# Scale, bias and gelu of the FFN's hidden tiles: from a VectorE pass plus one wide ScalarE pass to four ScalarE passes from PSUM

### What is the reference?

```python
def attention(tokens):                       # norm, then q, k, v = x @ W
    q, k = unit(q) * (q_gamma + 1) * 8, unit(k) * (k_gamma + 1) * 8
    sim = tanh((q @ k.T) / 50) * 50 / 8
    return (softmax(sim) @ v) @ Wo
def ffn(x):                                  # alpha = mean(abs(w), axis=1), 1 per row
    h = einsum('bsd,hd->bsh', x, alpha1 * sign(w1)) + b1
    h = gelu(h, approximate=False)
    return einsum('bsh,dh->bsd', h, alpha2 * sign(w2)) + b2
x = x + attention(layernorm(x))
x = x + ffn(layernorm(x))
```

### What was edited?

In the iterations, and in the tail after the last of them, the four h tiles are no longer taken by VectorE. ScalarE reads each from its PSUM bank and does scale, bias and gelu in one instruction of 128x512, which also frees the bank. TensorE's wait ahead of "y" is now for the four banks. The jobs of slots 6 and 7 are reordered: "v" 6 moves up into slot 6, the pair's values product "pv" 5 goes ahead of the h jobs, and h 3 moves into slot 7, behind the scores of pair 7. ScalarE does all four h tiles one after the other, between the exp of pair 6 and the tanh of pair 7.

```diff
-SCORES_AFTER, VALUES_AT, DENOMINATORS_BEFORE = 0, 3, 5
+SCORES_AFTER, DENOMINATORS_BEFORE = 0, 5
...
-    [(PREP, "v", 5), (FIN, "h", 0), (FIN, "h", 1), (NORM, "pv", 5), (FIN, "h", 2), (FIN, "h", 3)],
-    [(PREP, "v", 6), (PREP, "v", 7), None, (NORM, "pv", 6), (FIN, "y", 0), (FIN, "ty", 0)],
+    [(PREP, "v", 5), (PREP, "v", 6), (NORM, "pv", 5), (FIN, "h", 0), (FIN, "h", 1), (FIN, "h", 2)],
+    [None, (FIN, "h", 3), (PREP, "v", 7), (NORM, "pv", 6), (FIN, "y", 0), (FIN, "ty", 0)],
...
-LN1_POWER_AT, LN2_POWER_AT, GELU_AFTER = 3, 4, 6
-BY_SCALAR = ("qk", "v")
+LN1_POWER_AT, LN2_POWER_AT = 3, 4
+BY_SCALAR = ("qk", "v", "h")
...
-            def gelu(n, last_h):
-
-                taken(act, last_h)
-                nc.scalar.activation(hid[:, :, :], hid[:, :, :], ACT.Gelu).then_inc(gelu_done, 1)
+            def gelu(job, i):
+
+                act.wait_ge(work_full, job.number + 1)
+                nc.scalar.activation(hid[:, i, :], work[:, job.bank, :], ACT.Gelu, bias=b1_sb[:, i:i + 1],
+                                     scale=alpha1[:, i:i + 1]).then_inc(work_taken[job.bank], 1)
...
+                            if kind == "h":
+                                gelu(job_of(g, kind, i, prep, fin), i)
+                            elif kind in BY_SCALAR:
...
                 for j in range(PAIRS):
-                    takes(j, [0])
+                    gelus_first = j == PAIRS - 1
+                    takes(j, [0, 1] if gelus_first else [0])
                     tanh(j, 0)
-                    takes(j, [1])
+                    takes(j, [] if gelus_first else [1])
                     tanh(j, 1)
                     takes(j, [2])
                     exp(j, 0)
-                    takes(j, [VALUES_AT])
                     exp(j, 1)
-                    takes(j, [4, 5])
-                    if fin and j == GELU_AFTER:
-                        gelu(g - 1, job_of(g, "h", HT - 1, prep, fin))
+                    takes(j, [3, 4, 5])
 
             def last():
-                gelu(GROUPS - 1, last_job("h", HT - 1))
+                for i in range(HT):
+                    gelu(last_job("h", i), i)
...
                 elif kind == "y":
-                    pe.wait_ge(gelu_done, group + 1)
+                    for t in range(HT):
+                        taken(pe, find("h", t))
...
-                elif kind == "h":
-                    last = nc.vector.tensor_scalar(hid[:, i, :], bank, alpha1[:, i:i + 1], b1_sb[:, i:i + 1],
-                                                   ALU.mult, ALU.add)
...
                 for kind, i in LAST:
-                    if kind == "pv":
+                    if kind in ("pv", "h"):
                         continue
```

More of the change, by code:

```diff
@@ L296, in build @@
         x1_normed = sem("x1_normed")
-        gelu_done = sem("gelu_done")
         powers_ready = sem("powers_ready")
@@ L564, in takes @@
                         for kind_of, kind, i in slot_jobs(slot, prep, fin)[place]:
-                            if kind in BY_SCALAR:
+                            if kind == "h":
+                                gelu(job_of(g, kind, i, prep, fin), i)
+                            elif kind in BY_SCALAR:
                                 take(job_of(g, kind, i, prep, fin), kind, i, b if kind_of == NORM else 1 - b, g + 1)
```

### What does the profiler show before the change?

One profiled execution on the slowest core, in us unless ns is written; L12 is line 12 of the kernel. 1 busy time (PEld: TensorE's weight loads), 2 busy tenths in 40 slices (PEclk: granted clock), 3 DMA queues, 4 the chain that ended last, 5 costly groups with the idle time before them and its releaser, 6 DMA issues.

```text
span 1330.3 us, 20253 instructions
## 1 busy us (share of the span) xinstructions
PE 1184.8 (89%) x7560; PEld 575.7 (43%) x7560; DVE 733.2 (55%) x1001; ACT 901.4 (68%) x1203; POOL 480.1 (36%) x551
## 2 busy tenths in 40 slices
PE   6889989899998998989899998989999898997765
PEld 1444444444444444444444444444444444444431
DVE  5565565556456556555656654565655556463533
ACT  6777667686776678677677766668786666865340
POOL 0252525343243433424243342524325253333310
PEclk9999999999999999999999999999999999998887
DMA  3416134260523426152351614426161342605220
GB/s 111 112 33 164 52 97 111 56 168 17 152 71 95 113 56 152 33 137 76 83 136 47 161 33 111 97 67 157 30 163 46 101 107 63 153 23 137 72 71 17
DMA packets 78446, 122.43 MB, mean 92 GB/s; under 512 B 7952, under 2 KB 34576, under 8 KB 78352
## 3 DMA queue, kind: packets, MB, share of 16 engines
q1 hardware_dynamic: 77536, 120.36, 35.3%
q10 hardware_dynamic: 816, 0.80, 0.2%
HBM read 111.95 MB, written 9.18 MB: 91 GB/s over the span
## 4 chain that ended last, share of the span: by engine, by line
PE 59%; DVE 22%; DMA 9%; issue 4%; ACT 3%; SPq 1%; POOL 1%; DVEq 0%; ACTq 0%; POOLq 0%
PE score L693 13%; PE work L651 11%; PE work L631 9%; PE work L612 8%; DMA dens<-den_rows 7%; PE work L636 5%; PE work L675 5%; DVE o_sb L873 4%; DVE units L865 4%; PE work L642 3%; PE den_ps L706 3%; DVE newton L835 2%; DVE hid L901 2%; DVE rnorm L820 1%; DVE newton L833 1%
## 5 line engine op out<-in xcount | busy, mean ns | idle before, releaser
L478 POOL TENSOR_TENSOR key_sums<-probs 128x512 f32<-128x512 f32 x256 | 356.4, 1413 | 653.7 <-ACT probs L578 652.6
L573 ACT ACTIVATE probs<-score 128x1024 f32<-128x1024 f32 x256 | 262.6, 1034 | 140.6 <-PE score L693 140.6
L693 PE MATMUL score<-units 64*128 64x256 f32 x2048 | 276.4, 413 | 26.1 <-DVE units L865 26.1
L578 ACT ACTIVATE probs<-probs 128x1024 f32<-128x1024 f32 x256 | 258.8, 1075 | 0.2
L651 PE MATMUL work<-probs,v_sb 128*64 128x256 f32 x2048 | 250.5, 387 | 1.9 <-ACT v_sb L537 1.9
L693 PEld LDWEIGHTS score<-units 64*128 64x128 f32 x2048 | 201.5, 201 | 107.1 <-issue 54.6
L893 DVE COPY o_sb<-work 128x512 f32<-128x512 f32 x128 | 88.3, 690 | 261.7 <-PE work L651 261.7
L524 ACT ACTIVATE squares<-work 128x512 f32<-128x512 f32 x256 | 156.4, 611 | 47.5 <-PE work L631 46.7
L865 DVE TENSOR_TENSOR units<-raw,norms 128x1024 f32<-128x1024 f32 x128 | 181.5, 1419 | 12.0 <-DMA norms<-norm_rows 11.9
L651 PEld LDWEIGHTS work<-probs,v_sb 128*64 128x64 f32 x2048 | 136.2, 137 | 117.1 <-issue 58.2
L537 ACT ACTIVATE v_sb<-work 128x512 f32<-128x512 f32 x128 | 76.2, 613 | 112.2 <-PE work L636 112.1
(11 more groups left out here) (90 smaller groups left out, 1146.1 us busy)
## 6 DMA issues: line engine op xcount, KB each, us to landing
norms<-norm_rows SPq DMA_DIRECT2D x256, 256.0 KB, 5.0
dens<-den_rows SPq DMA_DIRECT2D x128, 256.0 KB, 4.4
norm_rows<-rnorm SPq DMA_DIRECT2D x17, 256.0 KB, 2.0
x_in<-in_tokens_dram SPq DMA_DIRECT2D x16, 256.0 KB, 3.6
residual<-in_tokens_dram SPq DMA_DIRECT2D x16, 256.0 KB, 2.9
out_dram<-out_sb SPq DMA_DIRECT2D x16, 256.0 KB, 2.3
probs<-in_Wkv_dram SPq DMA_DIRECT2D x2, 512.0 KB, 7.1
den_rows<-rden SPq DMA_DIRECT2D x64, 8.0 KB
```

The lines of the kernel that those rows point to most:

```text
L478: nc.gpsimd.tensor_tensor(key_sums[b][:, s, :, :], tiles[:, :, 0, :], tiles[:, :, 1, :], ALU.add)\
L573: nc.scalar.activation(probs[j % 2][s][:, :], score[:, s, :], ACT.Tanh, scale=1.0 / SOFTCLAMP).then_inc(scores_taken, 1)
L578: nc.scalar.activation(probs[j % 2][s][:, :], probs[j % 2][s][:, :], ACT.Exp, scale=SOFTCLAMP * DH ** -0.5).then_inc(probs_ready, 1)
L693: mm = nc.tensor.matmul(score[:, s, c:c + SEQ], keys, units[j % 2][own, 0, s * SEQ:(s + 1) * SEQ], start=True, stop=True)
```

### How fast was the old version?

| What | Value |
|---|---|
| Median of three runs | 1327.76 us |
| The profiled execution: its own time, its span | 1332.06 us, 1330.3 us |
| Busy: TensorE (PE), ScalarE (ACT), VectorE (DVE), GpSimd (POOL) | 89%, 68%, 55%, 36% |
| Shares of the chain that ended last | PE 59%, DVE 22%, DMA 9%, issue 4%, ACT 3% |
| Granted TensorE clock, mean (1.0 is full speed) | 0.962 |
| 15.40 us around slot 6 of one iteration (631.00 to 646.40 us): busy PE, DVE, ACT; clock | 12.34, 12.93, 9.85 us; 0.95 |
| 12.70 us around its slot 7 (646.40 to 659.10): the same | 10.81, 3.95, 8.00 us; 0.93 |
| 7.90 us after it (659.10 to 667.00, slot 0 of the next): the same | 7.88, 4.29, 6.12 us; 1.00 |

### What happened to the run time?

The kernel now needs 4.1% less time.

The kernel after the change takes 1274.19 us (median of four runs, 1273.51 to 1276.35), beside 1328.07 us before (1327.1 to 1331.33) on the same chip: a ratio of 0.9587, with a 95% interval of 0.9573 to 0.9601. That is 54 us less. The profiled execution spans 1271.7 us, at a mean granted clock of 0.977.

What follows compares the result with a forecast made beforehand. The prediction took TensorE waiting for VectorE in slots 6 and 7 to bound the kernel: 4.6 us an iteration less 0.8 of new waits, 3.8 in each of 14, plus 2 us of tail, gave 1275 us, range 1261 to 1297.

Steps and rivals of the forecast that it cites:

- The forecast of 3.8 us an iteration: Net gain claimed for slots 6 and 7 in each of 14 full iterations, 53 us in all.
- TensorE waits for VectorE's takes, 3.1 us an iteration.: Slots 6 and 7: TensorE waits 1.2 us ahead of h 2 and h 3, 1.9 us ahead of v 6.
- pv 5's copy, forecast to free its bank 2 us earlier: Slot 6: with pv 5 ahead of the h tiles, its bank comes free about 2 us earlier.
- The low clock behind these waits costs 1.5 us an iteration.: After the waits, low clock costs 0.9 us in the scores of pair 7 and 0.6 us in v 6.
- New waits for banks that the gelus free, 0.8 us an iteration.: Slot 7: h 3 and v 7 now wait for gelu-freed banks, estimated at 0.8 us an iteration.
- ScalarE has room for four gelus.: Slots 6 and 7: four gelus of about 0.7 us replace one of 1.91 us and fit ScalarE's idle time.
- The tail gains 2 us.: Tail after the iterations: gelus overlap the h products, gaining some 2 us.
- The strongest way to the other side, the clock staying low through slot 7.: Gaps behind the table load slow v 7, pv 6 and y: 6 us an iteration, about 1360 us; slower: chance 0.04.

### Why was the prediction right, and which terms were off?

Predicted were 1275 us (1261 to 1297); measured, 1274.2 us. The main cause of the gain: before the change VectorE gave PSUM banks back too late around slot 6, because the copy of pv 5 and the h takes stood among Newton steps (its passes that make the norms of q and k for the next group) in its program order, and TensorE stood still for them. Moving only the Newton steps behind those takes, with the old job order and the old gelu, cut the stretch from the turn of x2 (the transposes just ahead of slot 6) to the turn of y (those at the end of slot 7) from 22.17 to 17.63 us an iteration (1328.7 to 1298.8 us in all). Putting only pv 5's take late in the new kernel, 0.8 us later even than before the change, raised that stretch from 18.24 to 24.19 us (1370.8 us in all). The change reaches 18.24 us, and 14 times the 3.93 us gained there is 55 us; the tail gives 3.7 us more. The sum is close to the 58.6 us between the two profiled executions; the medians are 54 us apart.

The forecast of 3.8 us an iteration met the measured 3.93 in part by luck, since two errors offset each other. The waits, less the new ones, were forecast at 2.3 us and gave 3.5 (21.72 to 18.24 us, both at full clock); the clock was forecast at 1.5 us and gave 0.45 (from the mean of 22.17 to 21.72).

Point by point:

- *TensorE waits for VectorE's takes, 3.1 us an iteration.* Right. In the traced iteration the three waits ahead of h 2, h 3 and v 6 were 0.65, 0.50 and 1.67 us, 2.8 in all, and none of them is left as idle time of the matmuls after. (The 1.9 us forecast for v 6 was a mean that took in one wait of 5.4 us outside the 14 iterations.) pv 5's copy, forecast to free its bank 2 us earlier, ended 3.3 us earlier: 7.28 us after the turn of x2, against 10.62.

```profile
641.05 0.39 PE L670 MATMUL work<-x2T_hi,sgn1T 128*128 128x512 f16 x1 [0.65 <-DVE hid L901]
...
642.73 0.39 PE L670 MATMUL work<-x2T_hi,sgn1T 128*128 128x512 f16 x1 [0.50 <-DVE hid L901]
...
644.27 0.68 DVE L893 COPY o_sb<-work 128x512 f32<-128x512 f32 x1
```

- *The low clock behind these waits costs 1.5 us an iteration.* This term was mis-sized: it cost 0.5 us. The matmuls did run slower by that much, but two of the 14 iterations before kept the full clock and still took 21.72 us, against 22.1 to 22.3 us of the others. At full clock TensorE runs into the next wait sooner: 0.96 us ahead of pv 6, for the bank of v 6, which ScalarE takes only after the wide gelu, which itself waits for VectorE's take of h 3 (the lines below, from one of those two iterations). The prediction did not see this second path from VectorE to TensorE. It made up for most of what the clock did not give back, since the change ends it as well.

```profile
569.42 1.91 ACT L553 ACTIVATE hid<-hid 128x2048 f32<-128x2048 f32 x1 [5.16 <-DVE hid L901]
...
571.24 0.58 ACT L537 ACTIVATE v_sb<-work 128x512 f32<-128x512 f32 x1
...
571.87 1.95 PE L651 MATMUL work<-probs,v_sb 128*64 128x256 f32 x16 [0.96 <-ACT v_sb L537]
```

- *New waits for banks that the gelus free, 0.8 us an iteration.* Too much: the traced iteration has 0.37 us ahead of h 3. TensorE's time outside its busy time in the stretch fell from 4.21 us (in an iteration before at full clock) to 0.86 us.
- *ScalarE has room for four gelus.* Right: a gelu takes 777 ns (700 had been put in), with one table load into gelu as before, and the rest of the iteration stayed as long (56.38 us, 56.32 before).
- *The tail gains 2 us.* The overlap of the gelus with the h products gave 2.0 us (from the first h product to the first y product 6.51 us before, 4.54 after). Another 1.7 us came unforeseen: the eight y matmuls took 3.67 us where they had taken 5.37, at a granted clock of 1.00 and not 0.68; the wait ahead of them had been 2.94 us and was now 0.96.
- *The strongest way to the other side, the clock staying low through slot 7.* It did not happen: the granted clock is 1.00 in all 14 stretches. No kernel run here shows it in full. With the new job order alone, the clock fell behind gaps ahead of h 3 and v 7 in 8 of 14 iterations; in one of these pv 6 took 3.51 us and not 1.95, but y its usual 3.70, and the stretch grew by 1.5 us, not 6. With pv 5's take put late, the low clock lay in the scores of pair 7 (3.79 us), behind a wait of 4.09 us for VectorE, and pv 6 and y ran at full clock; that this kernel's 1371 us is near the 1360 of the forecast is chance.

The two halves of the change do not add up. The new job order alone gave nothing (1330.6 us), since the h takes then queued behind Newton steps on VectorE and TensorE waited 1.75 and 0.72 us for them. The fused gelu alone gave 9 us (1319.4 us), since h 2 then waited 2.31 us for the first gelu behind the exp and the table load, and v 6 another 0.57 us for pv 5's copy. Together they give 54 us: pv 5 and v 6 fill TensorE's time until the gelus come, and VectorE has no h take left that could hold a bank. The prediction treated the change as a whole and did not say this. So the VectorE passes removed (four of 0.80 us an iteration) are not by themselves the gain; when each bank comes free is. They may still count for what the new order of Newton steps alone did not reach, 1298.8 against 1274.2 us: there the Newton steps ended 12.80 us after the turn of x2, where they end at 10.84 after the change, and the rest of the iteration was 1.9 us longer. No run isolates that share.

### What carries over to other kernels?

Where jobs rotate through few PSUM banks, ask for each take what stands ahead of it in its engine's program order, and put work that nobody waits for yet (here the Newton steps) behind the takes: a four-line change of that order alone gave 30 of the 54 us here. When moving work ahead or behind, follow both ends, since the same edit cost 2 us an iteration later, where the norms came late. And price a slow clock by comparing whole stretches at either clock, not by adding up longer matmuls: the next wait swallowed 1.0 of 1.5 us in the kernel before, but with the new job order alone nearly all of it counted (matmuls 1.6 us longer, stretch 1.5).

### What was not expected of the hardware?

VectorE's Newton steps became longer when GpSimd summed keys at the same time. One of them (L837 before, L839 after), with two inputs from SBUF, takes 0.69 us by itself; it has a median of 0.69 us in the kernel before and 1.64 us after, where it runs beside GpSimd's sums; with the Newton steps moved behind the takes in the old kernel it is back at 0.69 us. The takes from PSUM did not show it: 0.80 and 0.69 us beside such sums. So after the change VectorE's Newton steps end only 1.1 us earlier in the iteration (10.84 us after the turn of x2, 11.94 before), less than the removed h takes would let one expect. The Trainium skill, "SBUF — State Buffer", section "Who interferes with whom", says that a VectorE instruction with two SBUF inputs contends with a GpSimd instruction that reads SBUF, and that one with at most one SBUF input, outside the two-port modes, does not; these traces agree, with 1.64 against 0.69 us.

The granted clock fell at one place or another of the iteration, not at a fixed one. In the kernel with the new job order alone it fell in the stretch in some iterations (21.9 us at 0.92, the rest 55.4 to 56.5 us, mostly at 1.00) and behind it in the others (20.35 us at 1.00, the rest 58.5 to 59.1 us at 0.97). After the change three of the first 13 iterations show it behind the stretch (57.4 to 58.0 us at 0.97, the others 55.6 to 57.1 us at 1.00), after the same wait of 1.48 us for `units` at which others kept the full clock. What decides it is not shown by these runs.
